# Graph layer and masked attention on eight cores: keys from the centred x1, probabilities as weights, two narrow last blocks, and other places in the schedule

## The diff under test

It does seven things. The keys are turned from `z1`, the centred and rectified x1, and not from `h1n`; the factor `beta / norm` of each key is multiplied in by the operation that adds the mask, and only the queries are normalised. The weighted sum has the probabilities as weights and the values as the moving operand, in twelve matmuls of 128 columns per tile, and comes out with nodes on partitions, so that it isn't turned at the end. The last block of 512 nodes becomes two of 256. The running maxima are kept in the buffers of p and no longer in `hT`. The products of h with the r and z weights are issued ahead of the message's. 26 of the 64 loads are whole, where 38 were (loads of block 0 included in both). The places of all steps in the schedule, and the order of the first loads, are other ones.

```diff
-AHEAD = 4
+AHEAD = 3
-WHOLE_LOADS = ((2, 5, 7), (0, 1, 2, 3, 4, 6), (1, 3, 4, 6), (1, 3, 4, 6), (2, 3, 4, 6), (2, 3, 4, 6), (2, 3, 4, 6), (2, 3, 4, 6))
+BLOCKS = (4, 4, 4, 4, 4, 4, 4, 2, 2)
+WHOLE_LOADS = ((5,), (0, 1, 3, 5, 7), (3, 5), (3, 5), (3, 5), (3, 5), (3, 5), (3, 5, 6))
...
-ADD, EXP, SUM, LOW, WEIGH = 1, 2, 5, 3, 7
-SPACING, TAIL_SPACING = 8, 2
+ADD, EXP, SUM, LOW, WEIGH = 1, 6, 6, 6, 13
+SPACING, TAIL_SPACING = 8, 4
...
-    mx = hT
+    mx = p32[:, 0:2, :].rearrange("p a c -> p (a c)")
...
         load_x(0)
+        load(0)
         load_x(1)
-        load(0)
+        load(1)
         load_x(2)
-        load(1)
...
         def take_h(g):
             act.wait_ge(s_hps, g + 1)
-            if g == 0:
-                act.wait_ge(s_mxt, 1)
...
         def keys(o):
             act.wait_ge(s_kps, o + 1)
-            if o == OWN:
-                nc.scalar.activation(q_hi[:, :], turned, ACT.Copy, scale=Q_SCALE)
-            nc.scalar.activation(k_hi[:, cols(o)], turned, ACT.Copy, scale=k_scale[:, :]).then_inc(s_kh, 1)
+            nc.scalar.activation(k_hi[:, cols(o)], GC[:, 0:width(o)], ACT.Copy, scale=K_SCALE).then_inc(s_kh, 1)
...
-        take_weighted(s_pv, s_wt)
...
         def normalise(g):
+            b = BLOCKS[g]
+            newton(ln_y[:, 0:2 * b], ln_t[:, 0:2 * b], ln_va[:, 0:2 * b])
+            nc.vector.tensor_scalar(part[:, nodes(g)], ln_y[:, b:2 * b], beta_part[:, :], None, ALU.mult)
+            nc.vector.tensor_scalar(h_scale[:, 0:b], ln_y[:, 0:b], H_SCALE, None, ALU.mult).then_inc(s_hs, 1)
...
         def add_mask(t):
+            dve.wait_ge(s_hs, block_of(t) + 1)
...
-            nc.vector.scalar_tensor_tensor(out=p32[:, t % PB, :], in0=masks(g)[:, t % Q, :], scalar=NEG * L_SCALE,
-                                           in1=LOG[t % 2], op0=ALU.mult, op1=ALU.add).then_inc(s_add, 1)
+            nc.vector.scalar_tensor_tensor(out=p32[:, t % PB, :], in0=LOG[t % 2], scalar=part[:, t:t + 1],
+                                           in1=masks(g)[:, t % Q, :], op0=ALU.mult, op1=ALU.add).then_inc(s_add, 1)
...
+        def h_parts(g):
+            h = hT[:, g % 2, 0:width(g)]
+            pe.wait_ge(s_hT, g + 1)
...
+            product(GC[:, 0:width(g)], 4, h, stop=False)
+            product(GA[:, 0:width(g)], 5, h, stop=False)
...
         def keys(o):
-            pe.wait_ge(s_h1n, o + 1)
+            pe.wait_ge(s_z1, o + 1)
             pe.wait_ge(s_x1, o + 1)
-            for r in range(R):
-                last = turn(block_cols(GC, r), h1n[:, r, :])
+            for r in range(BLOCKS[o]):
+                last = turn(block_cols(GC, r), z1[:, r, :])
             last.then_inc(s_kps, 1)
...
+        def add_weighted(t, hi, lo):
+            for r in range(R):
+                sums, final = block_cols(OUT, r), t == NT - 1
+                nc.tensor.matmul(sums, lhsT=block_cols(hi, r), rhs=vals_hi[:, t, :], start=t == 0 and r == 0, stop=False,
+                                 skip_group_check=True)
+                nc.tensor.matmul(sums, lhsT=block_cols(hi, r), rhs=vals_lo[:, t, :], start=False, stop=False, skip_group_check=True)
+                last = nc.tensor.matmul(sums, lhsT=block_cols(lo, r), rhs=vals_hi[:, t, :], start=False, stop=final,
+                                        skip_group_check=True)
+            return last
...
-            nc.tensor.matmul(OUT, lhsT=vals_hi[:, t, :], rhs=hi, start=t == 0, stop=False)
-            nc.tensor.matmul(OUT, lhsT=vals_hi[:, t, :], rhs=lo, start=False, stop=False)
-            nc.tensor.matmul(OUT, lhsT=vals_lo[:, t, :], rhs=hi, start=False, stop=t == NT - 1).then_inc(s_pv, 1)
+            add_weighted(t, hi, lo).then_inc(s_pv, 1)
...
         pe.wait_ge(s_flag, 1)
-        pe.wait_ge(s_qn, NCH)
-        turn_weighted(s_wt, s_ops)
```

More of the change, by code:

```diff
@@ L10 @@
 R = CH // P
-NCH = N // CH
 NT = N // P
[L13 to L17, removed]
+Q, H = 4, 2
+BLOCKS = (4, 4, 4, 4, 4, 4, 4, 2, 2)
+NB = len(BLOCKS)
+TILE0 = tuple(sum(BLOCKS[:b]) for b in range(NB))
+UNIT = NT // Q
+UNITS = UNIT * NT
+END = tuple(UNIT * (t + r) for t, r in zip(TILE0, BLOCKS))
+NPC = END[0] // 2
+NPIECE = UNITS // 2
+NLOAD = NPIECE // 2
+NMASK = NT // Q
+LOAD = Q * CH
 OWN = 0
@@ L34 @@
 STEP = {
[L35 to L39, removed]
+    "sums taken": 0, "h turned": -12, "msg product": 0, "hT": -1, "msgT": 1, "r, z and hn products": 2,
@@ new lines @@
+    "r, z and hn": 4, "in product": 4, "reset part": 5, "kept part": 7, "candidate's argument": 6, "candidate": 8,
+    "gate": 8, "gru turned": 9, "residual": 9, "norms": 14, "invert": 12, "invert again": 14, "normalise": 14,
+    "values high": 21, "keys turned": 15, "keys high": 18, "keys low": 20, "values low": 27, "norms kept": 16,
+    "h parts": -1, "centred": 13,
+}
+QUERY_STEP = {
+    "h1 normalised": 20, "queries turned": 23, "queries high": 23, "queries low": 25,
+}
+PRE_STEP = {
+    "sums taken": 0, "h turned": -9, "msg product": 5, "hT": -1, "msgT": 7, "r, z and hn products": 6,
+    "r, z and hn": 12, "in product": 7, "reset part": 9, "kept part": 9, "candidate's argument": 9, "candidate": 14,
+    "gate": 10, "gru turned": 11, "residual": 13, "norms": 19, "invert": 18, "invert again": 21, "normalise": 21,
+    "values high": 30, "keys turned": 21, "keys high": 23, "keys low": 22, "values low": 37, "norms kept": 26,
+    "h parts": 6, "centred": 18,
@@ L40 @@
 }
 LAST_STEP = {
[L42 to L46, removed]
-}
-ADD, EXP, SUM, LOW, WEIGH = 1, 2, 5, 3, 7
@@ L50 @@
-SPACING, TAIL_SPACING = 8, 2
+    "sums taken": 5, "h turned": -3, "msg product": 7, "hT": 9, "msgT": 14, "r, z and hn products": 11,
+    "r, z and hn": 16, "in product": 16, "reset part": 14, "kept part": 15, "candidate's argument": 19,
+    "candidate": 23, "gate": 21, "gru turned": 27, "residual": 22, "norms": 25, "invert": 33, "invert again": 35,
+    "normalise": 35, "values high": 40, "keys turned": 41, "keys high": 39, "keys low": 42, "values low": 49,
+    "norms kept": 42, "h parts": 9, "centred": 25,
+}
@@ L51 @@
+MASK_LEAD = 1
+ADD, EXP, SUM, LOW, WEIGH = 1, 6, 6, 6, 13
+SPACING, TAIL_SPACING = 8, 4
 SUMMED = NT - R
 def whole(n):
-    return n < NPC or n % NPC // 2 in WHOLE_LOADS[n // NPC]
+    return n < NPC or n // 2 % UNIT in WHOLE_LOADS[n // 2 // UNIT]
 def split_count(n):
@@ L66, in load_order, with block_of, step_of @@
     return sorted(range(NLOAD), key=lambda i: (2 * i if whole(2 * i) else 2 * i - AHEAD, i))
+def block_of(tile):
+    return max(b for b in range(NB) if TILE0[b] <= tile)
+def step_of(b):
+    return (STEP, PRE_STEP, LAST_STEP)[max(b - NB + 3, 0)]
 def tile_slots():
@@ L72, in tile_slots @@
     for t in range(NT):
-        g = t // R
-        first = NT * (g + 1) + (STEP if g < NCH - 1 else LAST_STEP)["keys low"] + 1
-        s = max(s + (SPACING if s < NCH * NT else TAIL_SPACING), first)
+        b = block_of(t)
+        first = step_of(b)["keys low"] if b != OWN else max(STEP["keys low"], QUERY_STEP["queries low"])
+        s = max(s + (SPACING if s < UNITS else TAIL_SPACING), END[b] + first + 1)
         slots.append(s)
@@ L98, in sem @@
         return ctx.enter_context(nc.semaphore(name))
[L101 to L103 removed]
+    ring = sb("adj_ring", [P, RING, LOAD])
+    split_hi = sb("split_hi", [P, SPLIT, LOAD // 2], f16)
+    split_lo = sb("split_lo", [P, SPLIT, LOAD // 2], f16)
     mring = sb("mask_ring", [P, MRING, Q, CH])
@@ L300, in piece @@
         load, half = n // 2, n % 2
-        home = ring[:, PLACE[load] % RING, :, :] if load >= MRING else mring[:, load, :, :]
-        return home[:, H * half:H * (half + 1), :]
+        home = ring[:, PLACE[load] % RING, :] if load >= MRING else mring[:, load, :, :].rearrange("p q c -> p (q c)")
+        return home[:, LOAD // 2 * half:LOAD // 2 * (half + 1)]
     def wait_piece(engine, n):
@@ L314, in masks, with nodes, width, cols @@
         return mring[:, g % MRING, :, :]
[L316 to L320, removed]
+    def nodes(b):
+        return slice(TILE0[b], TILE0[b] + BLOCKS[b])
+    def width(b):
+        return P * BLOCKS[b]
+    def cols(b):
+        return slice(P * TILE0[b], P * (TILE0[b] + BLOCKS[b]))
     block = ctx.enter_context(nc.Block())
@@ L448, in norms @@
                 act.wait_ge(s_vl, o)
-                act.wait_ge(s_h1n, o)
-            for r in range(R):
+                act.wait_ge(s_kps, o)
+            for r in range(BLOCKS[o]):
                 last = nc.scalar.activation(z1[:, r, :], x1[:, r, :], ACT.Relu, bias=mean_neg[:, r:r + 1])
             last.then_inc(s_z1, 1)
+        def norms(o):
             act.wait_ge(s_z1, o + 1)
-            for r in range(R):
+            if o:
+                act.wait_ge(s_n2taken, o)
+            for r in range(BLOCKS[o]):
                 last = nc.scalar.activation(sq[:, r, :], z1[:, r, :], ACT.Square, accum_out=n2[:, r:r + 1])
@@ L474, in values_high @@
             act.wait_ge(s_hs, o + 1)
-            for r in range(R):
```

(107 more changed lines are left out.)

207 lines of the change are left out of this document (100 added, 107 removed).

## The computation

```python
h = relu(layernorm(x))                       # x: 4096 x 128, adj: 4096 x 4096, all float32
agg = adj @ h
msg = relu(agg @ W_msg.T + b_msg)
r = sigmoid(msg @ W_ir.T + h @ W_hr.T + ...)
z = sigmoid(msg @ W_iz.T + h @ W_hz.T + ...)
n = tanh(msg @ W_in.T + b_in + r * (h @ W_hn.T + b_hn))
x = x + (1 - z) * n + z * h                  # called x1 below
h = relu(layernorm(x))
norm = linalg.norm(h, axis=1)
cos = beta * (h @ h.T) / (norm * norm.T + 1e-7)
P = softmax(cos + (1 - adj) * -1e9, axis=1)
out = x + P @ h
```

## The kernel as it stood

| | before |
|---|---|
| time, median of 3 runs | 386.16 us (385.52 to 386.94) |
| the profiled execution: its own time, span of its slowest core | 386.12 us, 384.5 us |
| spans of the 8 cores | 380.1 to 384.5 us |
| mean granted TensorE clock, by core | 0.944 to 0.958 |
| TensorE busy | 323.8 us (84%) |
| VectorE busy | 259.1 us (67%) |
| ScalarE busy | 190.7 us (50%) |
| DMA | 76.58 MB, mean 199 GB/s |

### One profiled run, no edit

How to read it: one execution, slowest core, us unless ns; L and a number is a source line. 1 busy time by engine, 2 the same in 40 slices (tenths; PEclk the granted TensorE clock), 3 DMA queues, 4 the chain that set the end, 5 groups by cost and what they waited for, 6 DMA issues and landing times.

```text
span 384.5 us, 4790 instructions; the slowest of 8 cores (380.1 to 384.5 us)
## 1 busy us (share of the span) xinstructions
PE 323.8 (84%) x1069; PEld 142.9 (37%) x1069; DVE 259.1 (67%) x577; ACT 190.7 (50%) x379; POOL 1.2 (0%) x9
## 2 busy tenths in 40 slices
PE   0689959989997999799989999899979997994283
PEld 0244414434443444344434443344434443441131
DVE  3789945786487747893689557782878278726762
ACT  0629014284465554673558354763655445434462
POOL 1000000000000000000000000000000000000000
PEclk9999969989998999999999999899989999998569
DMA  5999980688439963599079925994299806000000
GB/s 121 375 333 327 334 308 7 241 301 280 157 109 282 342 222 140 169 333 352 21 238 304 334 111 182 299 319 185 106 270 318 288 3 220 2 0 0 1 0 34
DMA packets 11119, 76.58 MB, mean 199 GB/s; under 512 B 1488, under 2 KB 1488, under 8 KB 2000
## 3 DMA queue, kind: packets, MB, share of 16 engines
q1 hardware_dynamic: 10800, 76.22, 59.7%
q10 hardware_dynamic: 288, 0.00, 0.0%
HBM read 75.96 MB, written 0.26 MB: 198 GB/s over the span
## 4 chain that ended last, share of the span: by engine, by line
PE 53%; DVE 22%; issue 9%; ACT 8%; DMA 4%; DVEq 1%; SPq 0%; ACTq 0%
PE ps L888 14%; PE ps L902 13%; DVE hT L611 5%; PE ps L895 4%; PE ps L896 4%; PE ps L897 4%; DMA xs<-x_nodes 4%; PE ps L867 4%; ACT h1n L470 3%; DVE p L739 2%; PE ps L956 2%; PE ps L988 2%; PE ps L989 2%; PE ps L957 2%; PE ps L958 2%
## 5 line engine op out<-in xcount | busy, mean ns | idle before, releaser
L888 PE MATMUL ps<-adj_ring,h 128*128 128x512 f32 x288 | 134.0, 602 | 0.0
L888 PEld LDWEIGHTS ps<-adj_ring,h 128*128 128x128 f32 x288 | 53.9, 191 | 52.7 <-issue 48.7
L592 DVE SCALAR_TENSOR_TENSOR split_lo<-adj_ring,split_hi 128x1024 f16<-128x1024 f32 x52 | 63.1, 1221 | 6.5 <-ACT split_hi L406 4.3
L406 ACT ACTIVATE split_hi<-adj_ring 128x1024 f16<-128x1024 f32 x52 | 51.7, 1044 | 0.3 <-DMA adj_ring<-adj_t 0.3
L483 ACT ACTIVATE p_hi<-p,p_bias 128x512 f16<-128x512 f32 x32 | 23.1, 721 | 46.4 <-DVE p L739 45.1
L895 PE MATMUL ps<-split_hi,h_hi 128*128 128x512 f16 x104 | 40.2, 386 | 0.0
L896 PE MATMUL ps<-split_lo,h_hi 128*128 128x512 f16 x104 | 40.0, 385 | 0.0
L897 PE MATMUL ps<-split_hi,h_lo 128*128 128x512 f16 x104 | 39.9, 384 | 0.0
L634 DVE SCALAR_TENSOR_TENSOR tT<-rT,qn 128x512 f32<-128x512 f32 x8 | 5.5, 692 | 47.3 <-ACT qn L437 47.3
L739 DVE SCALAR_TENSOR_TENSOR p<-mask_ring,ps 128x512 f32<-128x512 f32 x32 | 21.9, 686 | 17.3 <-PE ps L958 15.6
L902 PE MATMUL ps<-hT,wT 128*128 128x512 f32 x48 | 24.7, 625 | 4.8 <-ACT msgT L428 4.8
(11 more groups left out here) (109 smaller groups left out, 381.7 us busy)
## 6 DMA issues: line engine op xcount, KB each, us to landing
adj_ring<-adj_t SPq DMA_DIRECT2D x62, 1024.0 KB, 8.7
mask_ring<-adj_t SPq DMA_DIRECT2D x8, 1024.0 KB, 7.0
xs<-x_nodes SPq DMA_DIRECT2D x1, 1280.0 KB, 14.5
xs<-x_nodes SPq DMA_DIRECT2D x1, 512.0 KB, 8.4
wT<-weights_t SPq DMA_DIRECT2D x1, 448.0 KB, 25.8
xs<-x_nodes SPq DMA_DIRECT2D x1, 256.0 KB, 3.5
out_nodes<-x_rest SPq DMA_DIRECT2D x1, 256.0 KB, 3.1
bias<-biases ACTq DMA_DIRECT2D x1, 3.5 KB, 3.7
```

What stands on the lines that cost most here:

```text
L406: nc.scalar.activation(split_hi[:, split_buffer(n), :, :], piece(n), ACT.Copy, scale=A_SCALE).then_inc(s_hi, 1)
L592: nc.vector.scalar_tensor_tensor(out=split_lo[:, split_buffer(n), :, :], in0=piece(n), scalar=A_SCALE, in1=split_hi[:, split_buffer(n), :, ...
L888: last = nc.tensor.matmul(AGG[c % 2], lhsT=h0[:, j, :], rhs=piece(n)[:, u % H, :], start=j == 0, stop=j == NT - 1)
```

## Expected

The prediction took TensorE to bound the kernel in the middle; 3 us at the start, 6 in the middle and 12 in the tail made 386 − 21 = 365 us, with 356 to 377 us in 8 of 10 cases.

## Timing with the edit

Change in run time: -8.9%.

| | before | after |
|---|---|---|
| time, median of 4 runs each | 386.55 us | 351.86 us (351.41 to 353.13) |
| ratio, 95% interval | | 0.9107 (0.9071 to 0.9143) |
| the profiled execution: own time, span of its slowest core | 386.12 us, 384.5 us | 351.41 us, 349.0 us |
| mean granted TensorE clock, by core | 0.944 to 0.958 | 0.950 to 0.969 |

The kernel became 34.7 us faster. First the page after (busy time, share of the span, instructions; then the groups of the earlier trace rows and of the new product, columns as there).

A forecast was written before the change was run, and what follows sets the result against it.

The forecast's parts named there:

- TensorE bounds the middle, 37.34 of 40 us: Middle, 195 to 235 us: TensorE is busy 37.34 of 40 us and bounds the kernel, VectorE only 28.74.
- a forecast of 6 us for all of the middle: Middle: of some 9 us less TensorE work, only 6 us counted, as VectorE gets 29 us more work in all.
- 12 whole loads made split are 9 us of TensorE, of which 6 count: Aggregation: 48 units at 0.20 us, some 9 us less TensorE work; with VectorE's 24 more low parts, 6 us counted.
- The twelve narrow products with the probabilities as weights are even: Weighted sums: as many columns streamed in four times as many matmuls, counted as no gain and no loss.
- 3 us at the start: Start: ScalarE's copy of h no longer waits for the maxima, ending at 51.4 us, and the chain begins earlier; 3 us.
- 12 us in the last block: Tail, 46 us from the last block's sums at 338.7 us to the end: 12 us less in sum.
- Taking the norms off this path and halving its operations: Last block: keys no longer wait for norms, Newton steps and normalising, 6 us; half the width in some fifteen operations, 4 us.
- the chain of the block before as running into the last one: Last block: the chain of the block before now runs into it, named against the gains without a size of its own.
- The way to be slower: VectorE hands over late, 4 us a block: Seven blocks: TensorE waits some 4 us each for low parts, small matmuls cost double; ends at 391 us; slower given 0.04.

## Afterwards

### Why the prediction was wrong: it counted work and not the waits

**Main cause.** Some 20 of the 34.7 us come from TensorE no longer standing still in each block, and from the clock no longer falling behind such stops. The keys from z1 and the new places of the steps bring this together. A kernel with both, but with no more split loads, no narrow blocks and the old product, took 366.7 us against 386.7, and a block of the middle 36.6 us against 41.2, with TensorE busy for the whole of it. That is 23 us in its blocks 2 to 6, less 3 lost behind them, where the places of the wide last block were chosen by hand. It also kept the maxima in the buffers of p, the adjacency pieces split three and not four ahead, and the new order of the first loads, whose shares were not separated. Neither the keys nor the places did it alone, as tried. The keys from z1 in the old places took 386.8 us: TensorE's wait for the normalised keys became one of 15.8 us for their low parts, behind VectorE's 2.29 us on the mask. With the mask moved behind them too it took 383.3 us, and the next waits opened, 9.9 us for the low parts of p and 6.9 for the copies of the sums. The normalised keys in the new places (turned two slots later) took 397.8 us, with 34.7 us of waiting for them; places chosen anew for normalised keys stay an open rival. The more split loads are another 10 us: with the 38 whole loads put back the kernel took 361.9 us. The narrow blocks and the new product together make up the last 5 us (366.7 to 361.9), with those hand-chosen places in the difference. Which of the many new places counts for how much is open.

Point by point:

- *TensorE bounds the middle, 37.34 of 40 us.* True, and the step that failed. The prediction took only work off this stretch and left the other 2.7 us of 40 standing, a term put at nothing. They were waits, nearly 2 us of them for the normalised keys, a wait that it did count as ended, but in the last block alone. In blocks 2 to 6 the idle time went from 14.7 to 2.4 us. The granted clock, which on the slowest core fell to half behind the wait in three of the five blocks, gave 5 us more. Against a forecast of 6 us for all of the middle, these five blocks alone gave 27, and 22.4 of them with the 38 whole loads put back.
- *12 whole loads made split are 9 us of TensorE, of which 6 count.* The whole measured 10.0 us, close to the undiscounted 9, and by luck. Ten of the 12 loads lie in blocks 2 to 6, which is 8 us at the forecast's 0.20 us a unit. There, against the run with 38 whole loads, TensorE's busy time was 7.1 us lower and its idle time 2.4 us in place of nothing (0.4 of waits for the low parts, 1.6 for `gT`, the gates' result, also from VectorE, which rose to about 33 of 36 us in a block as forecast). So 4.6 us were left, and a discount was due. The rest came elsewhere: 5.0 us in block 1, where one load changed, and where the kernel with 38 whole loads took 38.9 to 44.8 us by core, the longer the more it waited for the first message and the lower its clock was behind that.
- *The twelve narrow products with the probabilities as weights are even.* Right: they start 0.056 us apart, 0.67 us a tile, where three wide ones took 0.65. That holds at the full clock. The kernel after ends at the half clock, where they start 0.107 us apart and the last tile takes some 1.2 us; the last tile of before ran at the full clock, 0.65 us. A stretch near the end of the kernel after:

```profile
343.00:345.00 2.00, 1.85 (x24) 1.58 (x21) 0.22 (x2) 0.00 (x0) 0.00 (x0) 0.50 0.04 8
```

- *3 us at the start.* The second copy of sums comes 4.1 us earlier, but not by that mechanism. The first comes 4.7 us later. The copy of h no longer waits for the maxima, but ScalarE's first message waits for its constants, which VectorE makes behind the maxima, until 57.1 us (53.2 before); VectorE gets to its maxima 3.9 us later, and x lands later as an adjacency load now stands ahead of it: 12.8 against 8.4 us for its second part. That the order of the loads is the reason was read off the trace and not tried. Block 1 then takes 8.8 us less: TensorE stands still for 3.6 us there and not 7.1 (the 2.0 us for the normalised keys are gone), and the clock is 0.96 and not 0.89.
- *12 us in the last block.* It was 4.4 us for all behind block 6: the two narrow blocks took 41.5 us where the wide one took 39.5, and what follows the last sums went from 45.8 to 39.4. From the last sums to the low part of the last keys it is 26.8 us, where it was 28.1. Taking the norms off this path and halving its operations were to give 10 us here and gave 1.3. From there to the first output operation it is 8.6 us, where it was 13.0; that gain of 4.4 goes with two tiles instead of four behind the keys and no turning of the sums. The forecast also named the chain of the block before as running into the last one, and put it at nothing. The path through the norms did not leave: in VectorE's order the low part of the last keys still comes behind the Newton steps, as these lines of the kernel after show (start, us, instruction).

```profile
332.75 0.17 DVE L705 TENSOR_SCALAR ln_va<-n 128x2 f32<-128x2 f32 x1 [0.84 <-ACT rT L485]
...
335.71 0.23 DVE L717 TENSOR_SCALAR keys_part_of_logits<-ln_y,beta_part 128x2 f32<-128x2 f32 x1
335.85 0.16 DVE L718 TENSOR_SCALAR h_scale<-ln_y 128x2 f32<-128x2 f32 x1
335.91 0.42 DVE L737 SCALAR_TENSOR_TENSOR k_lo<-ps,k_hi 128x256 f16<-128x256 f32 x1
```

  Two narrow blocks are two chains, and this is the cost that was left out: behind the last sums TensorE waits 2.7 us for the keys of the first before it may start the second's products.
- *The way to be slower: VectorE hands over late, 4 us a block.* It did not happen at that size: in blocks 2 to 6 VectorE had 3 to 5 us a block to spare, and TensorE waited for it 2.0 us in all five.

By the spans of the slowest cores, the forecast was 3 us at the start, 6 in the middle and 12 at the end, and it was 4.1 up to the second copy of the sums, 27.0 in blocks 2 to 6 and 4.4 behind them. The middle was too low by the waits and the clock behind them (some 17 us) and by some 4 us of TensorE work, and the end too high by 8 us. Of those some 10 us of work in the middle, 7.1 are the split loads'; where the other 3 come from is open.

### What to carry to other kernels

When an engine bounds a stage with 93% busy, list what ends the other 7%, stretch by stretch, before pricing its work: a wait that recurs in each block is paid in each block, and here the clock was at half behind some of them. Engines that run fixed orders can hand a wait on: here one of 18.7 us, taken away alone, came back as one of 15.8 us at the next step. So the change of the data path and the order of the steps around it have to be judged together. And where an operation is taken off the path by its data, look whether it still stands ahead in its engine's order.

### What the runs showed of the hardware

In the kernel before, a stop of TensorE of some 2 us was followed by the half clock on some occasions and not on others. On its slowest core the waits for `h1n` that end at 119.4, 241.8 and 283.7 us (2.04, 1.93 and 2.09 us) lie in the blocks with a clock of 0.96, those of 161.3 (2.03 us) and 201.6 us (1.74 us) in blocks with 1.00. Core 2 had the same wait at 241.8 us (1.92 us), and its clock stayed at 1.00. With the mask's place moved by a slot, the five waits (9.8 us in all, as before) lie in blocks of 1.00. So the length of the stop does not decide it alone, and what does is open. A fall cost 1.6 us of a block.

Matmuls of 128 and 512 columns with f16 operands start 0.056 and 0.216 us apart at 2.4 GHz, whichever operand is the weight, the weight loads hidden, and 512 columns start 0.43 us apart at 1.2 GHz. The two rates of the new product and its neighbour in the kernel after:

```profile
101.18 0.22 PE L1029 MATMUL ps<-xs,p_hi 128*128 128x128 f16 x1
101.24 0.22 PE L1030 MATMUL ps<-xs,p_lo 128*128 128x128 f16 x1
101.29 0.38 PE L936 MATMUL ps<-split_hi,h_hi 128*128 128x512 f16 x1
101.51 0.38 PE L937 MATMUL ps<-split_lo,h_hi 128*128 128x512 f16 x1
```

and two products of the kernel before in the stretch at the half clock:

```profile
121.47 0.63 PE L988 MATMUL ps<-p_hi,xs 128*128 128x512 f16 x1
121.90 0.63 PE L989 MATMUL ps<-p_lo,xs 128*128 128x512 f16 x1
```

The Trainium skill's page "TensorE: Matmul & The Clock Gate", section "Wait — 56ns, not 53.3ns?", states start-to-start times of 55.6 and 215.7 ns for 128 and 512 columns at the full clock and 426.7 ns for 512 at the half; the traces here agree.
